# Softmax denominators one step later, and stage borders with one barrier and a deferred wait for the last store

### What is the reference?

```python
def _L0_xattn_ref(q, k, v, wq, bq, wk, bk, wv, bv, wo, bo):
    NUM_HEADS = 16
    ...
    attn = jnp.einsum('bhqd,bhkd->bhqk', qh * SCALE, kh)
    attn = jax.nn.softmax(attn, axis=-1)
    out = jnp.einsum('bhqk,bhkd->bhqd', attn, vh)
    out = out.transpose(0, 2, 1, 3).reshape(B, Nq, C)
    return out @ wo.T + bo
...
x = x + jnp.tanh(g_xattn[0]) * _L0_xattn_ref(_layernorm(x, axis=-1), ctx_1024, ctx_1024, L0_xattn_wq, L0_xattn_bq, L0_xattn_wk, L0_xattn_bk, L0_xattn_wv, L0_xattn_bv, L0_xattn_wo, L0_xattn_bo)
x = x + jnp.tanh(g_ffn[0]) * _L0_ffn_ref(_layernorm(x, axis=-1), L0_ffn_w1_w, L0_ffn_w1_s, L0_ffn_w2_w, L0_ffn_w2_s, L0_ffn_h1_w, L0_ffn_h1_s, L0_ffn_h2_w, L0_ffn_h2_s, L0_ffn_w3_w, L0_ffn_w3_s)
x = x + jnp.tanh(g_xattn[1]) * _L1_xattn_ref(_layernorm(x, axis=-1), ctx_1024, L1_xattn_ln_scale, L1_xattn_ln_bias, L1_xattn_Wq, L1_xattn_Wkv, L1_xattn_Wo)
x = x + jnp.tanh(g_ffn[1]) * _L1_ffn_ref(_layernorm(x, axis=-1), L1_ffn_Wq, L1_ffn_Wkv, L1_ffn_Ws, L1_ffn_Wo, L1_ffn_bo)
```

### Which lines change?

In stage A `recip_sum` is done for tile T in step T in place of tile T+1, with a third buffer for the eighths; `block_v` comes one step earlier, the list of steps for the weight chunks is another, the bias of V arrives in a contiguous layout and is spread on POOL at step -3 in place of ahead of the loop, and `whole_bias` comes at T = 0 behind the row maxima in place of the end of step -1. Two banks of semaphores are allocated once and used by the stages in turn; GpSimd zeroes the other bank at the start of a stage, so that only the block's own barrier stands at a border, and the clearing with its barrier comes once, at the end of the kernel. The last store of A, F and C counts on a semaphore of its own, which SyncE, ScalarE, GpSimd and VectorE wait for at the start of the next stage; TensorE does not wait for it.

```diff
-CHUNK_STEPS = (-5, -4, -2, -1, 1, 3, 4, 5, 6, 7, 9, 11, 12, 13, 15, 17, 19, 20, 21, 23, 25, 27)
+CHUNK_STEPS = (-5, -4, 1, 2, 3, 4, 5, 6, 9, 10, 11, 12, 13, 14, 18, 19, 20, 21, 22, 26, 27, 28)
-@contextmanager
-def semaphores(nc, tag):
-
-    made = []
-
-    def sem(name):
-        made.append(nc.alloc_semaphore(name=f"{tag}_{name}"))
-        return made[-1]
-
-    yield sem
-    nc.clear_and_free_semaphores(made)
-    nc.all_engine_barrier()
+class Semaphores:
+
+    SIZES = (86, 65)
+
+    def __init__(self, nc):
+        self.nc = nc
+        self.banks = [[nc.alloc_semaphore(name=f"bank{i}_{k}") for k in range(n)] for i, n in enumerate(self.SIZES)]
+        self.stored = [nc.alloc_semaphore(name=f"{stage}_stored") for stage in "AFC"]
+        self.full_loaded = nc.alloc_semaphore(name="full_loaded")
+
+    def of(self, bank):
+        made, free = {}, iter(self.banks[bank])
+
+        def sem(name):
+            if name not in made:
+                made[name] = next(free)
+            return made[name]
+        return sem
+
+    def zero(self, eng, bank):
+        nums = sorted(s.num for s in self.banks[bank])
+        at = 0
+        for k in range(1, len(nums) + 1):
+            if k == len(nums) or nums[k] != nums[k - 1] + 1:
+                eng.sem_clear(range(nums[at], nums[k - 1] + 1))
+                at = k
+
+    def clear(self):
+        self.nc.clear_and_free_semaphores(self.banks[0] + self.banks[1] + self.stored + [self.full_loaded])
+        self.nc.all_engine_barrier()
 
 
...
-        eighth = sb("eighth", [P, 2, H, HALF // 4])
+        eighth = sb("eighth", [P, 3, H, HALF // 4])
...
-        x_out = [sem(f"x_out{i}") for i in range(XR)]
+        x_out = [sem(f"x_out{i}") if i != (NP - 1) % XR else out_sem for i in range(XR)]
...
-            for dst, src in ((vbias[:, :], bv.rearrange("(c p) -> p c", p=P)),
+            for dst, src in ((vbias[:, :], bv),
                              (obias[:, :], spread(bo.rearrange("(a n) -> a n", a=1), 0, P))):
-                sp.dma_start(dst, src, allow_slow_non_contiguous=True).then_inc(s_wide, 16)
+                sp.dma_start(dst, src).then_inc(s_wide, 16)
...
-                if T >= 2:
-                    pool.wait_ge(d_r, T - 1)
-                pool.tensor_tensor(eighth[:, T % 2, :, :], quarter[:, :, 0:HALF // 4],
+                if T >= 3:
+                    pool.wait_ge(d_r, T - 2)
+                pool.tensor_tensor(eighth[:, T % 3, :, :], quarter[:, :, 0:HALF // 4],
...
-            own.step(pool.memset(ones[:, :], 1.0))
-            pool.wait_ge(s_wide, 32)
-            for c in range(C):
-                ins = pool.tensor_tensor(vb_wide[:, c, :], ones[:, :], spread(vbias[:, c:c + 1], 1, P), ALU.mult)
-            ins.then_inc(s_vb, 1)
...
-                if (T + 1) % 8 == 0 and 0 <= (T + 1) // 8 < B:
-                    block_v((T + 1) // 8)
+                if (T + 2) % 8 == 0 and 0 <= (T + 2) // 8 < B:
+                    block_v((T + 2) // 8)
                 if T in CHUNK_AT:
                     round_chunk(CHUNK_AT[T])
+                if T == -3:
+                    pool.wait_ge(s_wide, 32)
+                    for c in range(C):
+                        ins = pool.tensor_copy(vb_wide[:, c, :], spread(vbias[:, c:c + 1], 1, P))
+                    ins.then_inc(s_vb, 1)
...
-                own.step(dve.tensor_reduce(rsum[:, T % RS, :], eighth[:, T % 2, :, :], AX.X, ALU.add))
+                own.step(dve.tensor_reduce(rsum[:, T % RS, :], eighth[:, T % 3, :, :], AX.X, ALU.add))
...
-                if 0 <= T + 1 < TILES:
-                    recip_sum(T + 1)
+                if T == 0:
+                    whole_bias()
+                if 0 <= T < TILES:
+                    recip_sum(T)
...
-                if T == -1:
-                    whole_bias()
...
+    return x_out[(NP - 1) % XR], 16 * len(range((NP - 1) % XR, NP, XR))
...
+            act.wait_ge(*stored)
...
+            pool.wait_ge(*stored)
+            sems.zero(pool, 0)
...
+            dve.wait_ge(*stored)
...
+            sp.wait_ge(*stored)
...
+        sems.clear()
```

More of the change, by code:

```diff
@@ L98, in newton, with first_attention @@
         own.step(eng.tensor_tensor(y, y, t, ALU.mult))
-def first_attention(nc, ident, gates, gates_src, x_src, x_dst, ctxT, wqT, wkT, wvT, woT, bias, H, ffn, head, w_stage, tag):
+def first_attention(nc, sems, out_sem, ident, gates, gates_src, x_src, x_dst, ctxT, wqT, wkT, wvT, woT, bias, H, ffn, head, w_stage, tag):
     B, _, S = ctxT.shape
@@ L143, in first_attention @@
     assert len(CHUNK_AT) == CHUNKS and TILES - 1 > max(CHUNK_STEPS)
-    with semaphores(nc, tag) as sem, ExitStack() as ctx:
+    sem = sems.of(0)
+    with ExitStack() as ctx:
         def sb(name, shape, dt=F32):
@@ L159, in first_attention @@
         vbias = sb("vbias", [P, C])
-        ones = sb("ones", [P, P])
         vb_wide = sb("vb_wide", [P, C, P])
@@ L328, in _ @@
             for i in range(XR):
-                sp.wait_ge(x_out[i], 16 * len(range(i, NP, XR)))
+                if i != (NP - 1) % XR:
+                    sp.wait_ge(x_out[i], 16 * len(range(i, NP, XR)))
             sp.wait_ge(s_scales, 16 * (len(ffn.scale_src) + 1))
@@ L848, in _, with cross_attention @@
             dve.wait_ge(d_inexact, 1)
-def cross_attention(nc, ident, gate, x_src, x_dst, ctxT, wqT, wkT, wvT, woT, bias, ln2, H, head, early, ahead, later, tag, setup=None):
+    return x_out[(NP - 1) % XR], 16 * len(range((NP - 1) % XR, NP, XR))
+def cross_attention(nc, sems, stored, out_sem, ident, gate, x_src, x_dst, ctxT, wqT, wkT, wvT, woT, bias, ln2, H, head, early, ahead, later, tag, setup=None):
     B, _, S = ctxT.shape
@@ L1283, in add_bias @@
                                    ALU.add).then_inc(r_biased, 1)
+            pool.wait_ge(*stored)
+            sems.zero(pool, 1)
             if setup:
@@ L1474, in chunk, with feed_forward @@
         return w[:, at + k * width + a:at + k * width + b]
-def feed_forward(nc, ident, gate, x_src, x_dst, fw, w, scales, s3, head, early, exact, tag):
+def feed_forward(nc, sems, stored, out_sem, ident, gate, x_src, x_dst, fw, w, scales, s3, head, early, exact, tag):
     BT = 4
@@ L1492, in feed_forward @@
     U = 2 * HC
-    with semaphores(nc, tag) as sem, ExitStack() as ctx:
+    sem = sems.of(1)
+    with ExitStack() as ctx:
         def sb(name, shape, dt=F32):
@@ L1514, in feed_forward @@
         x_in = [sem(f"x_in{i}") for i in range(XR)]
-        x_out = [sem(f"x_out{i}") for i in range(XR)]
+        x_out = [sem(f"x_out{i}") for i in range(XR - 1)] + [out_sem]
         stat, ln, e_xt, xt_raw, xt_hi, xt_lo = (sem(n) for n in ("stat", "ln", "pe_xt", "xt_raw", "s_xt_hi", "s_xt_lo"))
@@ L1555, in body @@
                 sp.dma_start(xd[b, :, 2:4, :], x[:, u, 2:4, :]).then_inc(x_out[u], 16)
+            sp.wait_ge(*stored)
             sp.dma_start(x[:, 0, :, :], xs[0]).then_inc(x_in[0], 16)
             blocks(sp, body)
-            for u in range(XR):
+            for u in range(XR - 1):
                 sp.wait_ge(x_out[u], 32 * (NB // XR))
@@ L1784, in _, with self_attention @@
             blocks(dve, body, own)
-def self_attention(nc, ident, gate, x_src, x_dst, wq_src, wk_src, wv_src, ws_src, wo_src, bo_src, B, H, topk, head, w_raw, raw, shared, spare):
+    return x_out[XR - 1], 32 * (NB // XR)
+def self_attention(nc, sems, stored, ident, gate, x_src, x_dst, wq_src, wk_src, wv_src, ws_src, wo_src, bo_src, B, H, topk, head, w_raw, raw, shared, spare):
     N = x_src.shape[0] // B
@@ L1843, in qk_made @@
         return tuple(2 + sum(qk_at(at, last) is not None and QK_AT[at][0] == k for at in range(s)) for k in "kq")
-    with semaphores(nc, "E") as sem, ExitStack() as ctx:
+    sem = sems.of(1)
+    with ExitStack() as ctx:
         def sb(name, shape, dt=F32):
@@ L2690, in _, with load_full @@
                 add_y(1, pair, high[:, 2 * pair:2 * pair + 2, :])
-def load_full(nc, fw, w):
-    with semaphores(nc, "G") as sem, nc.Block() as block:
-        loaded = sem("full_loaded")
+def load_full(nc, loaded, stored, fw, w):
+    with nc.Block() as block:
         @block.sync
         def _(sp):
+            sp.wait_ge(*stored)
             for i, src in enumerate(fw.src):
@@ L2710, in gated_layers @@
     with ExitStack() as ctx:
+        sems = Semaphores(nc)
         ident = ctx.enter_context(nc.sbuf_tensor("ident", [P, P], F32))
@@ L2730, in gated_layers @@
                 fw.w = w
-                first_attention(nc, ident, gates, (t["g_xattn"], t["g_ffn"]), t["x"], x1, t["ctxT"],
+                stored = first_attention(nc, sems, sems.stored[0], ident, gates, (t["g_xattn"], t["g_ffn"]), t["x"], x1, t["ctxT"],
                                 *(t[f"L0_xattn_{n}T"] for n in ("wq", "wk", "wv", "wo")),
@@ L2735, in gated_layers @@
                 with nc.If_eq(flag.val, 0):
-                    feed_forward(nc, ident, gates[:, 1, 0:1], x1, x2, fw, w, scales, s3, head, early, True, "F")
```

(12 more changed lines are left out.)

### What does the profiler show before the change?

How to read it: one execution, slowest core, us unless ns; L and a number is a source line. 1 busy time by engine, 2 the same in 40 slices (tenths; PEclk the granted TensorE clock), 3 DMA queues, 4 the chain that set the end, 5 groups by cost and what they waited for, 6 DMA issues and landing times. The chain is left out here.

```text
span 1976.1 us, 60623 instructions
## 1 busy us (share of the span) xinstructions
PE 1841.2 (93%) x26589; PEld 1493.8 (76%) x26589; DVE 1188.5 (60%) x1658; ACT 1083.7 (55%) x1900; POOL 723.0 (37%) x1009
## 2 busy tenths in 40 slices
PE   6898789999999999999799987999999999999997
PEld 4666568788887878887788876788777878887875
DVE  7787532432324233242555536888988888888885
ACT  4666443443434344342455544677777677867763
POOL 6877601000000000000333321556655565656552
PEclk8999989999999999999899998999999999999999
DMA  5331000000000000010201015212332233223211
GB/s 180 100 102 54 27 27 6 17 22 1 22 1 23 22 1 22 0 66 12 68 28 45 29 38 133 74 57 62 104 94 60 59 104 99 56 67 104 78 52 34
DMA packets 147133, 106.24 MB, mean 54 GB/s; under 512 B 20120, under 2 KB 143280, under 8 KB 146864
## 3 DMA queue, kind: packets, MB, share of 16 engines
q1 hardware_dynamic: 146864, 102.28, 17.6%
HBM read 76.77 MB, written 25.49 MB: 52 GB/s over the span
## 5 line engine op out<-in xcount | busy, mean ns | idle before, releaser
L2252 ACT ACTIVATE E_prob<-E_ps_s,E_negmax 128x1024 f32<-128x1024 f32 x256 | 284.7, 1114 | 144.6 <-DVE E_negmax L2565 144.2
L2565 DVE TENSOR_REDUCE E_negmax<-E_ps_s 128x1 f32<-128x1024 f32 x256 | 301.4, 1219 | 84.9 <-PE E_ps_s L2071 84.7
L2572 DVE STREAM_TRANSPOSE E_prob<-E_prob 128x1024 f32<-128x1024 f32 x256 | 303.9, 1226 | 23.8 <-ACT E_prob L2252 11.4
L2090 PEld LDWEIGHTS E_ps_o<-E_prob,E_vrep 32*64 32x64 f32 x15872 | 231.8, 130 | 65.2 <-ACT head L2278 56.7
L2090 PE MATMUL E_ps_o<-E_prob,E_vrep 32*64 32x128 f32 x15872 | 263.4, 274 | 13.0 <-ACT head L2278 3.6
L1676 ACT ACTIVATE F_raw<-F_ps,ffn_scales 128x512 f32<-128x512 f32 x128 | 88.1, 688 | 288.3 <-PE F_ps L1579 288.3
L1579 PE MATMUL F_ps<-F_ha,ffn_w_rounded 128*128 128x512 f32 x1024 | 240.7, 396 | 0.0
L1579 PE MATMUL F_ps<-F_hb,ffn_w_rounded 128*128 128x512 f32 x1024 | 240.2, 395 | 0.0
L1579 PEld LDWEIGHTS F_ps<-F_ha,ffn_w_rounded 128*128 128x128 f32 x1024 | 191.1, 188 | 48.2 <-issue 1.7
L1579 PEld LDWEIGHTS F_ps<-F_hb,ffn_w_rounded 128*128 128x128 f32 x1024 | 192.3, 188 | 46.7
L2470 POOL TENSOR_TENSOR head<-head 128x512 f32<-128x512 f32 x93 | 118.9, 1279 | 252.6 <-ACT head L2278 252.6
(11 more groups left out here) (319 smaller groups left out, 3902.4 us busy)
## 6 DMA issues: line engine op xcount, KB each, us to landing
E_vrep<-E_v_all SPq DMA_DIRECT2D x128, 256.0 KB, 3.1
shared<-in_L_ffn_h_wT SPq DMA_DIRECT2D x16, 512.0 KB, 4.1
E_v_all<-E_vst SPq DMA_DIRECT2D x32, 256.0 KB, 2.2
C_x<-x SPq DMA_DIRECT2D x20, 256.0 KB, 4.3
F_x<-x SPq DMA_DIRECT2D x9, 512.0 KB, 3.8
A_x<-in_x SPq DMA_DIRECT2D x16, 256.0 KB, 5.2
x<-A_x SPq DMA_DIRECT2D x16, 256.0 KB, 2.2
x<-F_x SPq DMA_DIRECT2D x16, 256.0 KB, 2.1
```

Of the source, the lines that this page charges most:

```text
L2090: mm = pe.matmul(low[64 * j:64 * j + 64, g, :], vrep[rows, slot, KB // 4 * (quarter % 2) + k, dh * j:dh * (j + 1)], prob[rows, u % 2, :, j ...
L2252: act.activation(prob[:, s // UT % 2, s % UT, j, :], ps_s[:, j, :], ACT.Exp, bias=negmax[:, at:at + 1], scale=1.0, accum_out=den[:, 2 * c ...
L2565: dve.tensor_reduce(negmax[:, at:at + 1], ps_s[:, j, :], AX.X, ALU.max, negate=True).then_inc(d_max, 1)
L2572: dve.transpose(at, at).then_inc(d_t, 1)
```

### How long did it take before?

| What | Value |
|---|---|
| median of 3 runs | 1980.09 us (1979.26 to 1983.3) |
| profiled execution, its time / its span | 1977.79 us / 1976.1 us |
| TensorE matmuls, busy over the span | 1841.2 us (93%) |
| VectorE / ScalarE / GpSimd busy | 60% / 55% / 37% |
| last work of stage A, of F, of C | near 249, 937 and 1195 us |
| a store of 256 KB at the end of A or F, issue to landing | 2.2 and 2.1 us |

### What did the forecast say?

Stage A was taken as bound by TensorE, except at batch starts by a chain through GpSimd and VectorE. 18 us there and 6.5 us at the borders, 24.5 us off 1980.1 us, gave 1956 us, range 1945 to 1968 us.

### What happened to the run time?

Run time went down by 1.3%.

The kernel takes 1953.69 us after the change (median of 4 runs, 1953.01 to 1955.05) against 1981.03 us before (4 runs, 1979.26 to 1983.3): a ratio of 0.9867 with a 95% interval of 0.985 to 0.9885, so it is faster, by 1.2 to 1.5%. The profiled execution took 1954.31 us with a span of 1952.6 us, 23.5 us shorter than that of before.

The account below looks back on a forecast made before the run.

Parts of the forecast that it names:

- The stall goes because the later reciprocal has a whole step of slack, about as long as the longest wait: Stage A batch starts: a step of slack for the reciprocal removes VectorE's waits, 26.2 us in 11, up to 6.4 us each.
- Chunks and the bias move away from the batch start: Stage A: weight chunks and the bias leave the batch start, beside the reciprocal's slack; no size of its own.
- Two thirds of 27 us in stage A come back, 18 us: Stage A: of 13.0 + 4.9 + 9.4 us of TensorE gaps and lost clock, about two thirds return, as GpSimd's work stays.
- the gap of 4.9 us: Stage A, before the scores at 35.6 us: TensorE idles while VectorE first does the mantissas and the bias.
- The granted clock comes back with the gaps: Stage A: clock falls around TensorE's gaps, 0.81 and 0.93 in two stretches; 9.4 us counted into the 27 us.
- The three borders lose 3 + 2 + 1.5 us: Stage borders: the store's landing overlaps the barrier and TensorE's first transposes, and one barrier goes; 6.5 us.
- The 8.5 us idle of TensorE at the second border: Second stage border: this idle time is largely issue, which stays.
- GpSimd may fall behind, which would make the kernel slower: Stage A: GpSimd's folds hold VectorE half a microsecond in 32 steps, borders gain nothing; 1996 us, chance of slower 0.02.

### Why was the prediction right, and where its reasons were not?

The forecast was 1956 us, between 1945 and 1968 us; the kernel took 1953.7 us, against 1981.0 us before. Behind the main cause, each step of the prediction is put in bold in a few words and then judged.

**The main cause.** Stage A, the first cross-attention, ends 15.1 us earlier in the trace, out of 23.5 us in all. At the start of each batch (8 of its 32 tiles) GpSimd had 7 us of other work ahead of its fold (the root of the layer norm, the blocks of V, a weight chunk), VectorE stood up to 6.4 us at a reciprocal that needs the fold, and TensorE ran dry behind it. Over the stage VectorE's waits there fell from 30.1 us to 0.4 us. With the edits to stage A alone the time fell by 16.1 us (ratio 0.9922, 0.9896 to 0.9948).

**The stall goes because the later reciprocal has a whole step of slack, about as long as the longest wait.** Half right. With the later reciprocals alone, VectorE's waits fell from 30.1 to 6.3 us over the stage and each later batch start came 5.9 to 6.1 us sooner, as said. But the next step gave 4.1 to 5.7 us of that back. TensorE then waited 11.7 us, in five waits, for the spread reciprocals (copies in which each reciprocal is repeated over the columns of its head, and which TensorE transposes), and GpSimd makes these behind the next fold. Alone the later reciprocals ended stage A 6.5 us earlier. With GpSimd made to spread ahead of the fold in that kernel, the giving back fell to 0.7 us or less and stage A ended 18.4 us earlier, which shows that order in GpSimd's queue as its cause.

**Chunks and the bias move away from the batch start.** The prediction named this beside the slack and gave it no size. With these moves alone (chunks, blocks of V and the biases) stage A ended 8.4 us earlier and the kernel took 1970.6 us against 1977.9 us. So they pay about as much as the slack, with which alone it ended 6.5 us earlier and the kernel took 1969.0 us. At the end of the stage the two parts add up: 6.5 + 8.4 = 14.9 us, and 15.1 us together. The expectation for the moves, 3 to 5 us off, was a miss.

**Two thirds of 27 us in stage A come back, 18 us.** 15.1 us came back in the trace. Counted as the prediction counted it, TensorE's gaps were 13.0 + 4.9 = 17.9 us and are 7.4 us now: 6.0 us at the spread reciprocals, and 1.4 us left of the gap of 4.9 us. The missing share of the granted clock, from 25 to 225 us in stretches of 25 us, fell from 10.0 to 4.5 us of work. That makes 16 of 28 us, rather less than two thirds. What was not foreseen is where the rest stays: at the first two batch starts TensorE idles 3.1 and 2.2 us for the spread reciprocals, and the projection behind the gap takes 3.58 and 2.47 us in place of 1.97 us.

**The granted clock comes back with the gaps.** The prediction counted the clock into the 27 us. The clock came back where no gap stayed: from 0.93 to 1.00 between 150 and 175 us. Between 25 and 50 us, where TensorE still idles 3.1 us, it rose only from 0.81 to 0.91. With the later reciprocals alone, a projection of eight matmuls behind a gap of 3.41 us took 3.33 us, against 1.97 us for the same one with no gap before it. So a gap cost about 1.4 us of that projection beside its own length. The Trainium skill, "TensorE: Matmul & The Clock Gate", section "HAM oscillation — how this bites in real kernels", tells the same of a kernel whose TensorE waits for DMA: the wait lowers its clock, so that the work behind it pays too. The traces agree, with a wait for GpSimd in place of one for DMA.

**The three borders lose 3 + 2 + 1.5 us.** They lost 2.4, 2.2 and 1.6 us in the trace, 6.25 us together, and the time fell by 6.4 us with the borders alone (ratio 0.9966, 0.9951 to 0.9982). With the last store awaited at the end of the stage again, 3.6 us of them were lost in its one trace, so 2.7 us belong to the barrier and clearing that went. The 8.5 us idle of TensorE at the second border did stay for the larger part: 6.26 us, which the profile again puts down to issue.

**GpSimd may fall behind, which would make the kernel slower.** It does fall behind at the batch starts, and that is the wait that came up in the place of the old one. But it catches up within the batch: between the batch starts after the change it still stands idle for the exponentials, 2.7, 2.0 and 1.7 us (6.4 us in all between 50 and 220 us, against 28.1 us between 50 and 235 us before). So the wait costs part of the gain and no more.

**What is luck and what is not settled.** The forecast was 24.5 us off, all of it before stage E, the self-attention that comes last. The medians differ by 27.3 us, the traces by 23.5 us, and the two halves, timed by themselves, give 16.1 + 6.4 = 22.5 us. Up to the first matmul with weights of stage E the traces differ by 20.6 us only; the other 2.9 us are stage E, whose code past its start is the same in all kernels and which takes from 769.9 to 775.5 us in the traces. The kernel before took 1981.0 us in the first comparison and 1977.9 us (23 runs, 1973.5 to 1983.1 us) beside the experiments, 3.1 us less. So it is in part luck that the time came out within 2.3 us of the forecast, and the 3.8 to 4.8 us by which the medians exceed the two sums were not traced further. Nor was it tried whether spreading ahead of the fold, which brought the kernel with the later reciprocals alone to 1956.5 us in its one run, would add to the whole change.

### What carries over to other kernels?

When a wait is taken away by more slack, look for the next consumer of the same late engine: its queue is still late, and the wait comes up again where its next result is needed. Count what stands ahead of each result in that queue; moving work to another step paid about as much as the slack alone (8.4 and 6.5 us of stage A), and making the small result that others stand at before the long one brought 11.8 us on top of that slack. At a border between stages, let each engine wait for the last store by itself, and only where it needs it.

### What did the runs show of the hardware that was not expected?

Clearing semaphores at the start of a stage seems to show on GpSimd. At the border from C to E the same store lets go ScalarE and GpSimd, but GpSimd begins 0.57 us after ScalarE, and TensorE's first matmuls with weights then wait for GpSimd. ScalarE, GpSimd and TensorE in the timeline of the kernel after:

```profile
1178.69 0.42 ACT L2275 ACTIVATE E_wq_hi<-e_w 128x256 fp32r<-128x256 f32 x1 [8.66 <-DMA x<-C_x]
```

```profile
1179.26 0.31 POOL L2540 MEMSET E_before<- 72x256 f32 x1 [25.07 <-DMA x<-C_x]
```

```profile
1182.06 0.47 PE L2075 MATMUL E_ps_o<-E_xt_hi,E_wk_hi 128*128 128x512 f32 x1 [0.79 <-POOL E_wk_lo L2461]
```

In the kernel before, which clears nothing there, the same two instructions begin 0.02 us apart:

```profile
1199.13 0.31 POOL L2497 MEMSET E_before<- 72x256 f32 x1 [26.95 <-POOLq L37]
```

```profile
1199.15 0.42 ACT L2235 ACTIVATE E_wq_hi<-e_w 128x256 fp32r<-128x256 f32 x1 [11.30 <-PEq L37]
```

That fits the clearing, which stands ahead of GpSimd's first instruction, but that it takes the 0.57 us was not tried by itself.
